# Graph attention on one core: query rows and exponentials read from PSUM instead of SBUF

### Which function is being tuned?

```python
q = (h @ Wq + bq).reshape(n, HD, HEADS) * scaling
k = (h @ Wk + bk).reshape(n, HD, HEADS)
v = (h @ Wv + bv).reshape(n, HD, HEADS)
s = jnp.einsum('edh,edh->eh', q[rows], k[cols])
m = jax.ops.segment_max(s, rows, num_segments=n)
e = jnp.exp(s - m[rows])
z = jax.ops.segment_sum(e, rows, num_segments=n)
attn = e / z[rows]
out = jax.ops.segment_sum(attn[:, None, :] * v[cols], rows, num_segments=n)
return out.reshape(n, -1) @ Wo + bo
```

### What was edited?

In the eight-head layer TensorE copies the query rows of each chunk's tile into one of two PSUM buffers, two chunks ahead, by a product with the identity; VectorE multiplies the keys by that copy. The exponentials of VectorE's rounds and of the rescale factor go to PSUM. The value rows of the table become 264 wide instead of 256 and hold a one behind each head's 32 values, so that the weighed row carries the exponential itself. ScalarE computes the exponentials of its own two rounds a second time, into SBUF. The number of rounds becomes a property of the graph, with the same value of six in both.

```diff
-KVW = QW + D
+KVW = 2 * QW
...
-        exps = None if qk else m.ps("exps", [P, SLOTS, 64])
+        exps = m.ps("exps", [P, SLOTS, 64])
+        of_q = m.ps("of_q", [P, 2, 512]) if qk else None
+        act_exps = m.sb("act_exps", [P, SLOTS, ROUNDS, h]) if qk else None
...
                     if qk:
-                        q = own[:, bass.ds(t, 1), :].to_broadcast([P, rounds, D + h])
+                        dve.wait_ge(q_ready, n)
+                        q = of_q[:, k % 2:k % 2 + 1, 0:D + h].to_broadcast([P, rounds, D + h])
                         dve.tensor_tensor(of_row, row[:, :, 0:D + h], q, ALU.mult).then_inc(multiplied, 1)
...
-                    row, w = rows[:, k, at, v0:v0 + D], wv[:, k, at, :, :]
-                    dve.tensor_tensor(w[:, :, :, 0:dh], row.rearrange("p r (h d) -> p r h d", d=dh),
-                                      w[:, :, :, dh:dh + 1].to_broadcast([P, w.shape[1], h, dh]), ALU.mult).then_inc(weighted, 1)
+                    w = wv[:, k, at, :, :]
+                    dve.tensor_tensor(w, rows[:, k, at, v0:v0 + h * av].rearrange("p r (h f) -> p r h f", f=av),
+                                      exps_of(k)[:, at, :].unsqueeze(3).to_broadcast([P, w.shape[1], h, av]), ALU.mult).then_inc(weighted, 1)
...
-                    factor = wv[:, k, ROUNDS, :, dh:dh + 1] if qk else exps_of(k)[:, ROUNDS, :].unsqueeze(2)
+                    factor = exps_of(k)[:, ROUNDS, :].unsqueeze(2)
...
-                        act.activation(wv[:, k, 0:ROUNDS + 1:step, :, dh] if qk else exps_of(k)[:, 0:ROUNDS + 1:step, :], score[:, k, 0:ROUNDS + 1:step, :], ACT.Exp).then_inc(exped, 1)
+                        act.activation(exps_of(k)[:, 0:ROUNDS + 1:step, :], score[:, k, 0:ROUNDS + 1:step, :], ACT.Exp).then_inc(exped, 1)
...
-                            act.wait_ge(exped, n)
-                            for r in range(dve_rounds, ROUNDS):
+                            act.activation(act_exps[:, k, of_act[0]:ROUNDS:step, :], score[:, k, of_act[0]:ROUNDS:step, :], ACT.Exp).then_inc(act_exped, 1)
+                            act.wait_ge(act_exped, n)
+                            for r in of_act:
                                 for e in range(h):
-                                    last = act.activation(wv[:, k, r, e, 0:dh], rows[:, k, r, v0 + e * dh:v0 + (e + 1) * dh], ACT.Copy,
-                                                          scale=wv[:, k, r, e, dh:dh + 1])
+                                    last = act.activation(wv[:, k, r, e, :], rows[:, k, r, v0 + e * av:v0 + (e + 1) * av], ACT.Copy,
+                                                          scale=act_exps[:, k, r, e:e + 1])
...
+                def copy_q(k, at):
+                    t = pe.value_load(listed[0:1, bass.ds(at, 1), 0], min_val=0, max_val=NT - 1)
+                    pe.matmul(of_q[:, k % 2, 0:D + h], c.ident[:, :], own[:, bass.ds(t, 1), :].rearrange("p a f -> p (a f)"), start=True, stop=True).then_inc(q_ready, 1)
...
                     for k in range(SLOTS):
+                        if qk:
+                            if k == 2:
+                                pe.wait_ge(own_rest, 16 * (NT - early))
+                            pe.wait_ge(multiplied, i * SLOTS + (k + 1))
+                            copy_q(k, at + (k + 2) if k + 2 < SLOTS else after + (k + 2 - SLOTS))
                         pe.wait_ge(weighted, i * SLOTS + (k + 1 + SLOTS))
...
-                    dve.tensor_tensor(kv_all[:, t, QW:KVW], of_prod[:, 1, 2 * D - half:half], bias[:, 2 * D:3 * D], ALU.add).then_inc(taken, 1)
+                    dve.tensor_tensor(heads(kv_all[:, t:t + 1, QW:KVW])[:, 0, :, 0:hd], by_head(of_prod[:, 1, 2 * D - half:half]), by_head(bias[:, 2 * D:3 * D]), ALU.add).then_inc(taken, 1)
...
+                dve.memset(heads(kv_all[:, :, QW:KVW])[:, :, :, hd], 1.0).then_inc(cleared, 1)
```

More of the change, by code:

```diff
@@ L14 @@
 TABLE_ROWS = NPAD + P
-ROUNDS = 6
-TAIL_ROUNDS = 2
-PAIRS = ROUNDS // TAIL_ROUNDS
+MOST_ROUNDS, TAIL_ROUNDS = 6, 2
 ROWE = 512
@@ L27 @@
 LISTS = 4
-SPARE = ROUNDS * (SLOTS - 1)
-MAX_WIN = -(-(N_EDGES + 3 * NT + ROUNDS * (TAIL + 2 * SLOTS)) // WIN)
+SPARE = MOST_ROUNDS * (SLOTS - 1)
+MAX_WIN = -(-(N_EDGES + 3 * NT + MOST_ROUNDS * (TAIL + 2 * SLOTS)) // WIN)
 MAX_COLS = MAX_WIN * WIN
-MAX_CHUNKS = MAX_COLS // ROUNDS
-MIN_FULL = (N_EDGES // P // 2 - (PAIRS - 1) * NT) // PAIRS
-MAX_FULL = MAX_CHUNKS - TAIL - SLOTS
 KEY_PAD = 4095
@@ L40, in table_row, with chunk_limits @@
     return (t + (1 if t >= DUMMY // P else 0)) * P
+def chunk_limits(rounds):
+    pairs = rounds // TAIL_ROUNDS
+    return (N_EDGES // P // 2 - (pairs - 1) * NT) // pairs, MAX_COLS // rounds - TAIL - SLOTS
 MANY_SEMS = 100
@@ L219, in build_neighbour_table @@
 def build_neighbour_table(nc, c, g, x_in=None, x_rows=None):
+    ROUNDS, PAIRS = g.rounds, g.rounds // TAIL_ROUNDS
+    MIN_FULL, MAX_FULL = chunk_limits(ROUNDS)
     XC = EX * CHAINS
@@ L916, in attend @@
     v0 = D + h if qk else 0
-    act_rounds = ROUNDS // 3 if qk else 0
+    act_rounds = 2 if qk else 0
     dve_rounds = ROUNDS - act_rounds
@@ L928, in attend @@
         score = m.sb("score", [P, SLOTS, ROUNDS + 1, h])
-        wv = m.sb("wv", [P, SLOTS, ROUNDS + (1 if qk else 0), h, av])
+        wv = m.sb("wv", [P, SLOTS, ROUNDS, h, av])
         recip = m.sb("recip", [P, 2, NT, h])
         part = m.ps("part", [P, SLOTS, 512])
-        exps = None if qk else m.ps("exps", [P, SLOTS, 64])
+        exps = m.ps("exps", [P, SLOTS, 64])
+        of_q = m.ps("of_q", [P, 2, 512]) if qk else None
+        act_exps = m.sb("act_exps", [P, SLOTS, ROUNDS, h]) if qk else None
         exps_of = lambda k: exps[:, k, 0:(ROUNDS + 1) * h].rearrange("p (r h) -> p r h", h=h)
@@ L938, in attend @@
         (own_in, own_rest, chunk_ready, multiplied, summed, maxed, shifted, exped, weighted, act_weighted, peaked, kept, part_sum,
-         rescaled, added, state_set, normed, scattered, passed, biased, gelued, bias_in, list_in, list_seen, den) = (
+         rescaled, added, state_set, normed, scattered, passed, biased, gelued, bias_in, list_in, list_seen, den, q_ready, act_exped) = (
             m.sem(s) for s in ("own_in", "own_rest", "chunk_ready", "multiplied", "summed", "maxed", "shifted",
                                "exped", "weighted", "act_weighted", "peaked", "kept", "part_sum", "rescaled", "added", "state_set",
-                               "normed", "scattered", "passed", "biased", "gelued", "bias_in", "list_in", "list_seen", "den"))
+                               "normed", "scattered", "passed", "biased", "gelued", "bias_in", "list_in", "list_seen", "den", "q_ready", "act_exped"))
         vectors_cleared = m.sem("vectors_cleared") if begin is not None else None
@@ L1198, in weigh_block @@
                         act.wait_ge(shifted, n)
-                        act.activation(wv[:, k, 0:ROUNDS + 1:step, :, dh] if qk else exps_of(k)[:, 0:ROUNDS + 1:step, :], score[:, k, 0:ROUNDS + 1:step, :], ACT.Exp).then_inc(exped, 1)
-                        if act_rounds and rounds < ROUNDS:
+                        act.activation(exps_of(k)[:, 0:ROUNDS + 1:step, :], score[:, k, 0:ROUNDS + 1:step, :], ACT.Exp).then_inc(exped, 1)
+                        of_act = [r for r in range(0, ROUNDS, step) if r >= dve_rounds]
+                        if act_rounds and not of_act:
                             act.wait_ge(exped, n)
@@ L1224, in _ @@
                 pe.sem_inc(part_sum, 2)
+                def copy_q(k, at):
+                    t = pe.value_load(listed[0:1, bass.ds(at, 1), 0], min_val=0, max_val=NT - 1)
+                    pe.matmul(of_q[:, k % 2, 0:D + h], c.ident[:, :], own[:, bass.ds(t, 1), :].rearrange("p a f -> p (a f)"), start=True, stop=True).then_inc(q_ready, 1)
                 def sum_block(i, rounds):
+                    if qk:
+                        at, after = pe.snap(i % LISTS * SLOTS), pe.snap((i + 1) % LISTS * SLOTS)
+                        pe.wait_ge(list_in, i * 16 + 32)
                     for k in range(SLOTS):
+                        if qk:
+                            if k == 2:
+                                pe.wait_ge(own_rest, 16 * (NT - early))
+                            pe.wait_ge(multiplied, i * SLOTS + (k + 1))
+                            copy_q(k, at + (k + 2) if k + 2 < SLOTS else after + (k + 2 - SLOTS))
                         pe.wait_ge(weighted, i * SLOTS + (k + 1 + SLOTS))
@@ L1236, in _ @@
                 full, blocks = blocks_of(pe)
+                if qk:
+                    pe.wait_ge(own_in, 16 * early)
+                    pe.wait_ge(list_in, 32)
+                    for k in range(2):
+                        copy_q(k, k)
                 with pe.Fori(0, full) as i:
@@ L2027, in program @@
             g = Names()
-            g.name = name
+            g.name, g.rounds = name, {"s": 6, "d": 6}[name]
             g.order, g.counts = m.sb(f"order_{name}", [P, NT], I32), m.sb(f"counts_{name}", [P, 3], I32)
@@ L2199, in _ @@
```

(3 more changed lines are left out.)

### Where does the old version spend its time?

How to read it: one execution, slowest core, us unless ns; L and a number is a source line. 1 busy time by engine, 2 the same in 40 slices (tenths; PEclk the granted TensorE clock), 3 DMA queues, 4 the chain that set the end, 5 groups by cost and what they waited for, 6 DMA issues and landing times. The chain is left out here.

```text
span 4276.5 us, 62081 instructions
## 1 busy us (share of the span) xinstructions
PE 2487.6 (58%) x14736; PEld 1796.9 (42%) x14737; DVE 2187.2 (51%) x5974; ACT 1231.9 (29%) x3505; POOL 1728.1 (40%) x1853
## 2 busy tenths in 40 slices
PE   7679975984344545356999633333345233333589
PEld 4465245621233333155999522222233122222378
DVE  5868986796566667553111233333355233333642
ACT  1037912695344443021444210000002000000044
POOL 0100001214677776511222465566653666655411
PEclk9589957997666766566999766666666667666689
DMA  4063005604666665312222233333332333333300
GB/s 147 16 179 96 0 3 138 170 28 124 167 177 180 179 182 156 92 48 63 75 76 75 67 86 86 86 89 93 86 79 57 90 88 91 89 86 86 64 27 19
DMA packets 245229, 399.76 MB, mean 93 GB/s; under 512 B 87856, under 2 KB 169310, under 8 KB 244902
## 3 DMA queue, kind: packets, MB, share of 16 engines
q0 software_dynamic: 97536, 294.37, 25.6%
q1 hardware_dynamic: 147622, 104.55, 9.1%
HBM read 358.61 MB, written 40.16 MB: 93 GB/s over the span
## 5 line engine op out<-in xcount | busy, mean ns | idle before, releaser
L1024 POOL DMA_INDIRECT gt_rows<-h_rows,gt_idx x912 | 864.7, 948 | 597.5 <-DVE gt_wv L1114 314.1
L1232 PE MATMUL gt_part<-gt_wv,all_ident 128*128 128x260 f32 x1824 | 563.9, 471 | 921.4 <-DVE gt_wv L1114 871.2
L1232 PEld LDWEIGHTS gt_part<-gt_wv,all_ident 128*128 128x128 f32 x1824 | 415.6, 236 | 1069.3 <-DVE gt_wv L1114 921.9
L1232 PE MATMUL att_part<-att_wv,all_ident 128*128 128x264 f32 x912 | 346.2, 550 | 406.1 <-remote 116.5
L1024 POOL DMA_INDIRECT att_rows<-kv_rows,att_idx x456 | 485.0, 1064 | 218.8 <-issue 153.3
L1133 DVE TENSOR_TENSOR gt_acc<-gt_acc,gt_part 128x260 f32 x184 | 78.2, 425 | 744.6 <-DMA y_rows<-qk_fill 328.1
L1232 PEld LDWEIGHTS att_part<-att_wv,all_ident 128*128 128x128 f32 x912 | 243.6, 277 | 508.3 <-issue 261.3
L1199 ACT ACTIVATE gt_exps<-gt_score 128x28 f32<-128x28 f32 (+1 forms) x184 | 35.7, 194 | 1382.0 <-DVE gt_score L1107 835.3
L1114 DVE TENSOR_TENSOR gt_wv<-gt_rows,gt_exps 128x1560 f32<-128x1560 f32 (+1 forms) x184 | 284.9, 1548 | 0.3 <-ACT gt_exps L1199 0.3
L1207 ACT ACTIVATE att_wv<-att_rows,att_wv 128x32 f32<-128x32 f32 x1088 | 245.1, 309 | 51.9 <-issue 45.8
L1513 PE MATMUL ex_up<-ex_xe,ex_w 128*128 128x128 f32 x1760 | 207.2, 276 | 12.6 <-DVE ex_xe L1477 12.6
(11 more groups left out here) (490 smaller groups left out, 4906.1 us busy)
## 6 DMA issues: line engine op xcount, KB each, us to landing
ex_w<-in_W SPq DMA_DIRECT2D x16, 1024.0 KB, 7.4
gt_rows<-h_rows,gt_idx POOLq DMA_INDIRECT x912
ixbs_parts_bc<-key_parts_s SPq DMA_DIRECT2D x14, 1024.0 KB
ixbs_parts_bc<-key_parts_s SPq DMA_DIRECT2D x28, 512.0 KB
ixbd_parts_bc<-key_parts_d SPq DMA_DIRECT2D x14, 1024.0 KB
ixbd_parts_bc<-key_parts_d SPq DMA_DIRECT2D x28, 512.0 KB
att_rows<-kv_rows,att_idx POOLq DMA_INDIRECT x456
y_rows<-ex_y POOLq DMA_DIRECT2D x55, 128.0 KB
```

Of the source, the lines that this page charges most:

```text
L1024: pool.indirect_dma_start(out=rows[:, k, r * ROUNDS // rounds, :], out_offset=None, in_=table, in_offset=bass.IndirectOffsetOnAxis(ap=idx[ ...
L1232: last = pe.matmul(part[:, k, 0:h * av], c.ident[:, :], wv[:, k, r, :, :].rearrange("p h f -> p (h f)"), start=(r == 0), stop=(r == ROUNDS ...
```

### How long did it take before?

| what | before |
|---|---|
| median of 3 runs | 4261.4 us |
| profiled execution | 4278.09 us |
| its span | 4276.5 us |
| granted TensorE clock, mean | 0.753 of full speed |
| VectorE busy | 2187.2 us (51%) |
| GpSimd busy | 1728.1 us (40%) |
| ScalarE busy | 1231.9 us (29%) |
| TensorE matmul busy | 2487.6 us (58%) |
| bytes moved by DMA | 399.76 MB, mean 93 GB/s |

### What happened to the run time?

The kernel needs nearly the same time, 0.5% more.

The changed kernel takes 4289.36 us in the median of 13 runs (4275.31 to 4307.9), the kernel before 4264.82 us in 13 runs (4258.48 to 4279.06): 1.005 of its time, interval [1.0034, 1.0065]. I had said 4216 us and faster. The profiled executions differ by less than the medians, 4285.0 against 4276.5 us, since the other stages of single executions vary: behind the eight-head layer the profiled execution of the changed kernel was 11.5 us shorter. The eight-head layer shows the loss, in one execution of each kernel.

The account below looks back on a forecast made before the run. GpSimd's gather issue was taken to bound the eight-head layer's full chunks: about 50 us from shorter gathers, less 5 us of costs, took 4261.4 less 45 to about 4216 us, with 8 chances in 10 for 4192 to 4244 us.

Parts of the forecast that it names:

- GpSimd's gather issue sets the pace, so nearly all of the saving lies on the path: Eight-head layer's full chunks: GpSimd spends 358.6 of 500 us in 333 gathers, 116.9 between them; about 50 us saving, nearly all counted.
- the gathers would shrink from 1077 to 948 ns: GpSimd's gathers in the eight-head full chunks: 128 ns less each, 42.6 us over 333, about 50 us over all 408.
- One more TensorE product per chunk, a second exponential, wider rows and a tighter loop: 5 us: Costs set against the gain, including 1.5% wider table rows and possibly more slot waits: 5 us taken off the saving.
- VectorE follows GpSimd: Eight-head layer's full chunks: VectorE is busy for about 330 of 500 us, so it follows GpSimd's pace.
- The strongest way to a slower kernel: In-order TensorE issues query copies behind the previous chunk's sums; VectorE waits 1 us more in 92 chunks, near 4300 us; slower: 0.05.
- VectorE's operations keep their length: VectorE's long products from PSUM: four-head product over 1560 elements 1772 ns, query product over 1584 now 1811 ns.
- A product of two SBUF operands stretches the gather beside it: GpSimd's gather beside such a VectorE product took 1.56 us, beside the one-operand reduction 0.95; removing both products gives about 950 ns.
- the chance of 0.86 for a faster kernel: Chance given to the whole kernel being faster by over 0.5%; within 0.5% had 0.09, slower 0.05.

### Why was the prediction wrong?

**The main cause.** The shorter gathers bought nothing, and TensorE's query copies with the waits that belong to them cost half a per cent. The change put one more of TensorE's signals into the round between VectorE, ScalarE and TensorE: VectorE may not begin a chunk's query product before TensorE has signalled its copy. With those copies and the wait for them the changed kernel took 1.0050 of the time of the kernel before (4289.36 against 4264.82 us). With both taken out, and everything else of the change left, it took 1.0002, interval [0.9989, 1.0016]; with both left in and VectorE reading the query rows from SBUF as before, 1.0049, interval [1.0031, 1.0068]. That the copies cost the time is shown by this pair, which differs in nothing else. That they do it through late signals is read from the traces; no run had the copies without VectorE's wait for them.

**GpSimd's gather issue sets the pace, so nearly all of the saving lies on the path.** This is the step that failed. That the gathers would shrink from 1077 to 948 ns was right: the 408 gathers of the full chunks (those of six rounds) took 386.9 us instead of 439.0, and 52 us were freed. (The sum had 949 where the row has 948, which changes it by 0.3 us.) None of it reached the end: the full chunks took 649.6 us instead of 629.0. VectorE was busy 400 us of the full chunks in both kernels and idle 229 us before and 250 us after; GpSimd's saved time became waiting for a slot. Two runs show that the length of GpSimd's work is not the limit with the copies in: with 51 us of idle fills added to GpSimd in the changed kernel the time was 1.0058 of the kernel before, hardly more than without them, and with the gathers stretched to 1082 ns again it was 1.0049. Short gathers without the copies were in no run, so what they would be worth in the kernel before stays open. I had taken an engine that is busy or between two gathers for 475 of 500 us to be on the path. It was an engine that runs ahead into four slots until they are full; the 26 us of waits for a slot, few and up to 11 us long, were the sign that something behind it stalled.

**One more TensorE product per chunk, a second exponential, wider rows and a tighter loop: 5 us.** This term of the sum was far too small. The copies with their waits alone account for the step from 1.0002 to 1.0049, about 20 us, and I had counted the product and not the signal that comes with it. The other parts cost little: without the copies the rest of the change took 1.0002, interval [0.9989, 1.0016], and the wider rows alone 1.0004, interval [0.9984, 1.0023].

**VectorE follows GpSimd.** VectorE's idle time of 229 us before the change was where the limit could have been read. 115 us of it lay ahead of one operation, the addition of TensorE's sum, and the trace showed that sum finished up to 16 us earlier. Signals of TensorE and ScalarE reach the waiting engine late while gathers are in flight: additions began 91 us late in all over 60 chunks, 126 us with the change. When GpSimd let its gathers land before every second chunk, the changed kernel's 126 us fell to 1.9 us, and the time by which TensorE's sums began late from 75 to 4.5 us. That run took 1.0016 of the kernel before, interval [1.0001, 1.0031], although GpSimd waited 107 us for landings, so part of the loss does seem to hang on these delays; it was not faster than the kernel before. The Trainium skill, "Perfetto Trace Analysis", section "Per-engine timelines", says that the propagation of a semaphore update is outside what the profiler reports of an instruction. The trace agrees: up to 16 us lie between the recorded end of a sum and the addition that waits for it. A profile models the ends of TensorE's instructions, but ScalarE's signals, up to 7.5 us late in the kernel before, show the same.

**The strongest way to a slower kernel: TensorE issues the copies late behind the sums, and VectorE waits 1 us more per chunk; 4300 us.** The place was right and the time near, the mechanism was not. TensorE's copies were not late: the one for a product at 1154.16 us had ended at 1142.80. Late was the signal. In the changed kernel all 54 us that VectorE stood ahead of its query products were waits for a finished copy with the keys present; before, all 62 us were waits for keys. Set against the kernel before, these waits are no longer, and it is ahead of TensorE's sum that VectorE was idle more, 154 us instead of 115. Set against the change with the copies taken out, both waits are longer: over all full chunks 60 us instead of 49 ahead of the query products and 154 instead of 143 ahead of the sums, in one profiled execution each. That its 4300 us lay near the 4289 us measured was luck. Whether the copies need the rest of the change to do their full harm isn't settled: the kernel before with the copies alone took 1.0013, interval [0.9991, 1.0034], which holds no loss and two thirds of the change's.

**VectorE's operations keep their length.** Right. The query product took 1804 ns from PSUM, 1811 before, and VectorE's busy time in the full chunks stayed at 400 us.

**A product of two SBUF operands stretches the gather beside it.** Right: with both products reading one operand from PSUM no gather in 408 took more than 1.2 us, with the query product back on SBUF 61 did. The Trainium skill, "SBUF — State Buffer", section "Who interferes with whom", says that a VectorE instruction with two SBUF inputs contends with GpSimd instructions that read SBUF, and infers that descriptor generation isn't held up by it. The gathers here were (1.56 us instead of 0.95), so the measurement decides.

The range of 4192 to 4244 us rested on one sum with one sign. One profile can't show what the time does when GpSimd's work alone changes; without a run that does, the chance of 0.86 for a faster kernel was too high.

### What carries over to other kernels?

An engine that runs ahead into a ring of buffers looks busy whatever sets the pace; before a saving on it is counted, look at who frees its buffers and what that engine stands idle for, operation by operation. Compare the start of each waiting operation with the end of what it waits for, and when they are many microseconds apart the signal may be the cost: be wary of adding another hop through that engine to spare another one time. A saving in one engine's work can be tested cheaply the other way round: add as much work to it and see if the time moves.

### What did the runs show of the hardware?

While indirect gathers ran in the eight-head layer, TensorE's semaphore increments were seen by the waiting engine up to 16 us after it was free and the instruction had ended, and ScalarE's up to 7.5 us (both in the kernel before). When GpSimd let its gathers land ahead of every second chunk, they were seen almost at once (1.9 us of lateness over 60 additions). The delay doesn't grow with the bytes: in the four-head layers, with rows of 1072 bytes instead of 2080 or 2112, it is worse, up to 22 us. In the changed kernel:

```profile
2682.24 2.90 PE L1250 MATMUL gt_part<-gt_wv,all_ident 128*128 128x260 f32 x12 [0.32 <-issue]
```

```profile
2687.20 0.20 DVE L1110 TENSOR_REDUCE gt_new_peak<-gt_score 128x4 f32<-128x28 f32 x1
2704.59 0.43 DVE L1137 TENSOR_TENSOR gt_acc<-gt_acc,gt_part 128x260 f32 x1 [17.19 <-issue]
```

The first row is TensorE's sum of the chunk, done at 2685.1, the second pair VectorE, free at 2687.4 and released at 2704.59: 17 us late. Over 60 chunks of the first four-head layer the additions were 290 us late in the changed kernel and 325 us in the one before. VectorE's own increments showed no such delay: ScalarE's exponentials, which wait for them, began 2.0 us late in all over 60 chunks of the eight-head layer in either kernel. SyncE is slowed in the same stretches: of its 433 register and branch instructions between 1100 and 1600 us of the kernel before, 100 took about 0.70 us each. What holds all this up, and why VectorE's increments pass, the traces don't show, and no run tried it.
